# Graph attention on one core: the values computed by the same seven block products as queries and keys

**Profile.** One profiled execution on the slowest core, in us unless ns is written; L12 is line 12 of the kernel. 1 busy time (PEld: TensorE's weight loads), 2 busy tenths in 40 slices (PEclk: granted clock), 3 DMA queues, 4 the chain that ended last, 5 costly groups with the idle time before them and its releaser, 6 DMA issues.

```text
span 3426.8 us, 105565 instructions
## 1 busy us (share of the span) xinstructions
PE 3219.1 (94%) x44896; PEld 2384.0 (70%) x44896; DVE 2885.2 (84%) x3441; ACT 2163.2 (63%) x3632; POOL 2056.1 (60%) x1513
## 2 busy tenths in 40 slices
PE   7999999999997999999999999999999999999998
PEld 6777777777775666666666666666666666666666
DVE  6555455555557999999999999999999999999997
ACT  2111111111115778888888888888888888888885
POOL 3233333233233567877777777777777777777765
PEclk9999999999998999999999999999999999999999
DMA  4445445445454556666666666565665566656554
GB/s 153 130 129 165 128 140 157 121 144 138 112 154 133 147 159 174 179 177 169 185 171 178 173 182 174 169 186 167 179 182 168 175 174 187 170 167 186 158 143 129
DMA packets 385366, 549.09 MB, mean 160 GB/s; under 512 B 194176, under 2 KB 194176, under 8 KB 384896
## 3 DMA queue, kind: packets, MB, share of 16 engines
q1 hardware_dynamic: 384896, 542.35, 56.2%
HBM read 407.38 MB, written 134.74 MB: 158 GB/s over the span
## 4 chain that ended last, share of the span: by engine, by line
DVE 28%; issue 11%; PE 10%; POOL 8%; ACT 7%; DMA 1%; SPq 1%; DVEq 0%; POOLq 0%; ACTq 0%
DVE prob_t L1098 16%; DVE prob_all L1086 10%; ACT prob_all L976 4%; PE mixed L912 3%; PE score L880 3%; POOL qk_part L823 3%; PE mixed L896 2%; POOL att L786 2%; POOL att L789 1%; DMA x_res<-in_x_dram 1%; POOL z L800 1%; ACT att L996 1%; ACT att_odd L996 1%; DVE neg_max L1086 1%; SPq L683 1%
## 5 line engine op out<-in xcount | busy, mean ns | idle before, releaser
L976 ACT ACTIVATE prob_all<-prob_all,neg_max 128x1024 f32<-128x1024 f32 x1024 | 1170.6, 1144 | 207.6 <-DVE neg_max L1086 203.8
L1086 DVE CUSTOM_DVE_ANT_0 prob_all<-score,mask 128x1024 f32<-128x1024 f32 x1024 | 1197.2, 1203 | 26.2 <-PE score L880 25.8
L1098 DVE STREAM_TRANSPOSE prob_t<-prob_all 128x2048 f32<-128x2048 f32 x512 | 1180.6, 2306 | 1.3 <-ACT prob_all L976 1.3
L896 PE MATMUL mixed<-prob_t,v_block 32*64 32x256 f32 x32768 | 984.4, 379 | 1.8 <-issue 1.1
L880 PE MATMUL score<-qk_part 64*128 64x512 f32 x6144 | 854.2, 409 | 131.9 <-DVE neg_max L1086 119.2
L896 PEld LDWEIGHTS mixed<-prob_t,v_block 32*64 32x64 f32 x32768 | 713.7, 131 | 237.1 <-issue 119.6
L880 PEld LDWEIGHTS score<-qk_part 64*128 64x128 f32 x6144 | 553.1, 185 | 420.1 <-DVE neg_max L1086 259.1
L823 POOL TENSOR_TENSOR qk_part<-qk_part 128x1536 fp32r<-128x1536 f32 x126 | 441.1, 3501 | 242.4 <-ACT qk_part L981 236.4
L265 POOL TENSOR_TENSOR x_lo<-mask,x_hi 128x1024 fp32r<-128x1024 f32 x64 | 155.9, 2448 | 589.7 <-ACT x_hi L338 589.7
L338 ACT ACTIVATE x_hi<-mask 128x1024 fp32r<-128x1024 f32 x64 | 66.3, 1060 | 579.4 <-DVE mask L412 384.8
L800 POOL TENSOR_TENSOR z<-z,x_res 128x512 f32<-128x512 f32 x120 | 154.5, 1288 | 266.5 <-ACT z L1007 252.4
(11 more groups left out here) (95 smaller groups left out, 3934.3 us busy)
## 6 DMA issues: line engine op xcount, KB each, us to landing
v_block<-v_all SPq DMA_DIRECT2D x1024, 96.0 KB, 2.2
qk_all<-out_qk SPq DMA_DIRECT2D x256, 256.0 KB, 3.0
adj_in<-in_adj_dram SPq DMA_DIRECT2D x128, 512.0 KB, 5.4
qk_part<-qk_all SPq DMA_DIRECT2D x256, 256.0 KB, 4.4
x_raw<-in_x_t_dram SPq DMA_DIRECT2D x32, 1024.0 KB, 7.9
v_all<-out_v SPq DMA_DIRECT2D x512, 64.0 KB, 1.9
qk_part<-qk_all SPq DMA_DIRECT2D x256, 128.0 KB, 2.9
v_block<-v_all SPq DMA_DIRECT2D x512, 64.0 KB, 3.3
```

Source lines behind the costliest of these rows:

```text
L896: last = nc.tensor.matmul(mixed[cols, i, 0:QT * BLK], v_block[rows, 2 * j + odd, :], prob_t[rows, u % 2, 0:2 * FJ, :, :] .rearrange("p (e ...
L976: nc.scalar.activation(prob(b, t, e), prob(b, t, e), ACT.Exp, bias=neg_max[:, t % RING, e:e + 1], scale=-1.0, accum_out=row_sum[:, u % 2, ...
L1086: nc.vector.tensor_tensor_reduce(out=prob(b, t, e), in0=score[e][:, :], in1=mask[:, par ^ (t // STEPS), t % T + T * e, :], scale=-SCALE / ...
L1098: nc.vector.transpose(prob_t[:, u % 2, 0:2 * FJ, t % T, :].rearrange("p (e j) r -> p e j r", e=2), prob_all[:, first:second + 1:second - f ...
```

**Old kernel.**

- time, median of 3 runs: 3430.19 us (3426.2 to 3435.21)
- profiled execution: its own time / its span: 3428.56 us / 3426.8 us
- busy over the span: TensorE, VectorE, ScalarE, GpSimd: 94%, 84%, 63%, 60%
- granted TensorE clock, mean: 0.994
- first matmul of `project`, first matmul of `attend`: 12.5 us, 1039.8 us
- last matmul of `project` starts at about: 1035 us

**Computes.**

```python
def _L0_gnn_ref(inputs, adj, Wq, bq, Wk, bk, Wv, bv, Wo, bo):
    bs, n, _ = inputs.shape                      # 16, 1024, 512; 8 heads of 64
    q = (inputs @ Wq + bq).reshape(bs, n, N_HEADS, HEAD_DIM)
    k = (inputs @ Wk + bk).reshape(bs, n, N_HEADS, HEAD_DIM)
    v = (inputs @ Wv + bv).reshape(bs, n, N_HEADS, HEAD_DIM)
    logits = jnp.einsum('bqhd,bkhd->bhqk', q, k) / np.sqrt(HEAD_DIM)
    mask = (adj > 0)[:, None, :, :]
    logits = jnp.where(mask, logits, NEG_INF)
    attn = jax.nn.softmax(logits, axis=-1)
    out = jnp.einsum('bhqk,bkhd->bqhd', attn, v).reshape(bs, n, EMBED_DIM)
    out = out @ Wo + bo
    return jax.nn.relu(out)

x = _layernorm(x + _L0_gnn_ref(x, adj, ...), axis=-1)
```

**Change tried.**

- V is computed with channels on the partitions, as Q and K are, by the same seven products: a step now has six tiles (two each for Q, K, V) of six matmuls, and V0 and V1 are gone, and with them the x block B12. The tiles go round a ring of eight banks.
- VectorE writes a finished V tile with its bias back into its PSUM bank, and then transposes it there in 32 x 32 blocks into the SBUF buffer `v_out`, which has one copy. It is stored by one transfer a step, in runs of 4 KB, where 32 transfers a batch in runs of 256 bytes were used. The host orders the columns of Wv and bv so that `v_all` keeps its layout.
- x is loaded by transfers that ScalarE issues, after the last x block of the batch is split; three slots hold split x blocks instead of five.
- 21 weight blocks instead of 14 and the separate Wv are prepared, interleaved, before the first batch; GpSimd makes Wv's sums.
- Output tiles of Q and K go round a ring of four buffers.

`attend` is not changed.

```diff
     A11, A12, S4, A22, S1, S2, S3 = range(7)
...
-    X_RING = 5
...
-    STEP_M1, STEP_M2, STEP_M6, STEP_V0, STEP_M7, STEP_M5, STEP_M4, STEP_M3, STEP_V1 = range(STEPS)
...
+    B11, B21, T2, T3, T1, T4, B22 = X_ITEMS = range(7)
+    X_RING = 3
+    TILES = 6
+    QK_TILES = 4
+    BANKS = 8
+    OUT_RING = 4
+    STEP_M1, STEP_M2, STEP_M6, STEP_M7, STEP_M5, STEP_M4, STEP_M3 = STEPS = range(7)
+    FACTOR = (A11, A12, S2, S3, S1, A22, S4)
+    OUTS = {STEP_M2: (0, 0), STEP_M5: (2, 1), STEP_M4: (2, 0), STEP_M3: (0, 1)}
+    OUT_STEPS = tuple(OUTS)
     W_SUMS, X_SUMS = (S1, S2, S4, S3), (T2, T3, T1, T4)
-    W_ORDER = (A11, A12, S2, S3, S1, A22, S4)
+    W_ORDER = tuple((c, n) for c in (A11, A12, S2, S1) for n in range(3)) + ((S3, 0), (S4, 0), (S3, 1), (S3, 2)) + \
+        tuple((A22, n) for n in range(3)) + ((S4, 1), (S4, 2))
...
-        wv_lo = sb("wv_lo", [P, KD, D], F32R)
...
+        w_hi = sb("w_hi", [P, 7, 3, 2, 2 * P], F32R)
+        w_lo = sb("w_lo", [P, 7, 3, 2, 2 * P], F32R)
+        bias = sb("bias", [P, 3, PAIRS], F32)
         x_raw = sb("x_raw", [P, KD, N], F32)
         x_hi = sb("x_hi", [P, X_RING, 2, HALF], F32R)
         x_lo = sb("x_lo", [P, X_RING, 2, HALF], F32R)
         u2 = sb("u2", [P, TILES, HALF], F32)
         u3 = sb("u3", [P, TILES, HALF], F32)
...
-        out_v = sb("out_v", [P, V_RING, D], F32)
...
-        bank = [ctx.enter_context(nc.psum_tensor(f"bank{n}", [P, HALF], F32)) for n in range(2 * TILES)]
+        out = sb("out", [P, OUT_RING, HALF], F32)
+        v_out = sb("v_out", [P, FJ // 2, 2, BLK], F32)
+        w_raw = ((u3[:, 0:2, :], u3[:, 2:4, :]), (out[:, 0:2, :], out[:, 2:4, :]),
+                 (u3[:, 4:6, :], v_out[:, :, :, :].rearrange("p (k j) a r -> p k (j a r)", k=2)))
+        spare = [mask[:, n, :, :].rearrange("p q n -> p (q n)").bitcast(F32) for n in range(2)]
+        w_sums = (u2[:, 0:QK_TILES, :].rearrange("p j n -> p (j n)"), spare[1], spare[0])
+        bank = [ctx.enter_context(nc.psum_tensor(f"bank{n}", [P, HALF], F32)) for n in range(BANKS)]
...
+        def bank_of(b, step, j):
+            return bank[(filled_at(b, step, j) - 1) % BANKS][:, :]
...
+            def store(b, step):
+                chunk, half = OUTS[step]
+                for j in range(QK_TILES):
+                    which, m = j // 2, j % 2
+                    n = out_number(b, step, j)
                     emptied(sp, b, step, j)
...
-                    for a in range(KB):
-                        sp.dma_start(v_all[one(b), :, :, KB * tile + a, :].rearrange("o h c d -> c (o h) d"),
-                                     out_v[a * BLK:(a + 1) * BLK, tile % V_RING, :].rearrange("c (h d) -> c h d", h=HEADS)
-                                     ).then_inc(v_out[tile % V_RING], 16)
+                    sp.dma_start(qk_all[one(b), chunk + m, :, which, half * HALF:(half + 1) * HALF]
+                                 .rearrange("o p n -> p (o n)"), out[:, n % OUT_RING, :]).then_inc(out_done[n % OUT_RING], 16)
+                emptied(sp, b, step, TILES - 1)
+                sp.dma_start(v_all[one(b), 2 * chunk:2 * chunk + KB, :, half * FJ // 2:(half + 1) * FJ // 2, :]
+                             .rearrange("o h c j d -> (o h c) (j d)"), v_out[:, :, :, :].rearrange("p j a r -> p (j a r)")
+                             ).then_inc(v_stored, 16)
...
+            def load_w(which, w):
+                for k in range(2):
+                    sp.dma_start(w_raw[which][k], w[k * 2 * P:(k + 1) * 2 * P, :].rearrange("(k p) n -> p k n", p=P)
+                                 ).then_inc(w_in[which], 16)
+
+            load_w(0, wq)
+            load_w(1, wk)
+            load_w(2, wv)
...
+                store(b, STEP_M2)
+                store(b, STEP_M5)
+                if b >= BATCH - 2:
+                    load_qk(b - BATCH + 2)
+                store(b, STEP_M4)
+                if 1 <= b <= QT:
+                    load_adj(b - 1)
+                store(b, STEP_M3)
...
                     low_x(b, item)
+                    if b == 0 and item == B11:
+                        sum_w(nc.gpsimd, 2)
...
+            terms = [(i, l, k) for i, l in TERMS for k in range(2)]
             for b in range(BATCH):
...
+                for step in STEPS:
+                    c = FACTOR[step]
+                    pe.wait_ge(x_lo_done, b * len(X_ITEMS) + step + 1)
                     for j in range(TILES):
...
-                            items = V_HALF[step][1]
-                            terms = [(i, l, k) for i, l in TERMS for k in range(KD)]
...
-                                last = nc.tensor.matmul(to[j][:, :], x[i][:, place(b, items[k // 2]), k % 2, j * P:(j + 1) * P],
-                                                        wv_parts[l][:, k, :], start=n == 0, stop=n == len(terms) - 1)
+                        which, m = j // 2, j % 2
+                        before = filled_at(b, step, j) - 1 - BANKS
+                        if before >= 0:
+                            emptied(pe, before // TILES // len(STEPS), before // TILES % len(STEPS), before % TILES)
+                        if b == 0 and m == 0:
+                            pe.wait_ge(w_lo_done, W_ORDER.index((c, which)) + 1)
+                        for n, (i, l, k) in enumerate(terms):
+                            last = nc.tensor.matmul(bank_of(b, step, j), w[i][:, c, which, k, m * P:(m + 1) * P],
+                                                    x[l][:, place(b, step), k, :], start=n == 0, stop=n == len(terms) - 1)
                         last.then_inc(filled, 1)
...
+            def load_x(b, n):
+                if b:
+                    act.wait_ge(x_lo_done, b * len(X_ITEMS))
+                cols = slice(n * HALF, (n + 1) * HALF)
+                act.dma_start(x_raw[:, :, cols], xt[one(b), :, cols].rearrange("o (k p) n -> p (o k) n", p=P)
+                              ).then_inc(x_in[n], 16)
...
+            for n in range(2):
+                load_x(0, n)
+            for n, (c, which) in enumerate(W_ORDER):
+                high_w(c, which)
+                if n == 0:
+                    high_x(0, B11)
+                if n == 5:
+                    high_x(0, B21)
+            high_x(0, T2)
             act.wait_ge(bias_in, 48)
...
+            nc.scalar.activation(bias[:, 0, :], bias[:, 0, :], ACT.Copy, scale=SHRINK).then_inc(bias_done, 1)
             act.wait_ge(bias_done, 1)
...
             for b in range(BATCH):
                 for j in range(TILES):
                     copy_m1(b, j)
...
+                if b:
+                    high_x(b, T2)
+                for item in (T3, T1, T4, B22):
                     high_x(b, item)
                 if b + 1 < BATCH:
...
+                    for n in range(2):
+                        load_x(b + 1, n)
+                    for item in (B11, B21):
...
+                got = bank_of(b, step, j)
                 dve.wait_ge(filled, filled_at(b, step, j))
+                if step == STEP_M2:
+                    dve.wait_ge(act_emptied, b * TILES + j + 1)
+                else:
+                    dve.wait_ge(dve_emptied, dve_count(b, step - 1, j))
                 if step == STEP_M6:
...
                     nc.vector.tensor_tensor(u2[:, j, :], u2[:, j, :], got, ALU.add).then_inc(dve_emptied, 1)
...
+                    return
+                if step == STEP_M7:
                     nc.vector.tensor_tensor(u3[:, j, :], u2[:, j, :], got, ALU.add).then_inc(dve_emptied, 1)
...
-                        dve.wait_ge(v_out[tile % V_RING], (b * QT + tile) // V_RING * KB * 16)
-                    nc.vector.tensor_tensor(out_v[:, tile % V_RING, :], got, bias_v[:, :], ALU.add
...
+                    return
+                if step == STEP_M5:
+                    nc.vector.tensor_tensor(u2[:, j, :], u2[:, j, :], got, ALU.add).then_inc(u4_done, 1)
+                if which < 2:
+                    out_free(dve, b, step, j)
+                    to = out[:, out_number(b, step, j) % OUT_RING, :]
                 else:
...
+                    to = got
+                chunk = OUTS[step][0] + m
+                plus = bias[:, which, chunk:chunk + 1]
+                if step == STEP_M4:
+                    nc.vector.scalar_tensor_tensor(out=to, in0=u3[:, j, :], scalar=plus, in1=got, op0=ALU.add,
+                                                   op1=ALU.subtract).then_inc(dve_emptied, 1)
+                else:
+                    u = u3 if step == STEP_M5 else u2
+                    nc.vector.scalar_tensor_tensor(out=to, in0=got, scalar=plus, in1=u[:, j, :], op0=ALU.add,
+                                                   op1=ALU.add).then_inc(dve_emptied, 1)
+
+            def turn_v(b, step, j):
+
+                n = b * len(OUTS) + OUT_STEPS.index(step)
+                if n:
+                    dve.wait_ge(v_stored, n * 16)
+                dve.wait_ge(dve_emptied, dve_count(b, step, j))
```

(124 more changed lines are left out.)

148 lines of the change are left out of this document (9 added, 139 removed).

**After the run.** The edit saved 2.4% of the run time.

The changed kernel takes 3348.36 us (median of 4 runs, 3347.93 to 3349.98) against 3428.9 us before, a ratio of 0.9763 (95% interval 0.9746 to 0.978): 80.5 us less, almost twice the forecast gain and 16 us under the range. Against the 13 later runs of the kernel before, which the experiments are compared with (3426.4 us), it is 78.0 us less. The profiled execution has a span of 3348.2 us.

What follows compares the result with a forecast made beforehand. TensorE was taken to bound the projection, where the change acts. 3430 - 45 (fewer matmuls) + 3 (last turns and store) = 3388 us; a few old waits disappear, so 3386 us, range 3364 to 3408.

Steps and rivals of the forecast that it cites:

- TensorE sets the pace of the projection: Projection, first 1,036 us: TensorE busy for 371.8 of 380 us, VectorE for 52% and GpSimd for 31%.
- the twelve matmuls come off the path: Projection: 252 instead of 264 matmuls a batch, 2.8 us less each, 45 us over 16 batches.
- VectorE has room for the new work: Projection, each batch: evictions 31.5, sums 8.7 and turns 4.6 us make 45 of 59 us, still under TensorE.
- A turn out of PSUM: VectorE's transposes, eight a batch: estimated at a quarter of a 128x2048 transpose, 0.58 us each, 4.6 us.
- the strongest rival of the forecast: One v_out buffer and twelve operations in M5 cost 4 us more per batch, giving 3450 us; slower in all 0.04.
- the T4 chain: After M7's last eviction: T4's sums, high and low part, about 8.0 us, must fit into M5's 8.4 us.
- I allow the 1.6 us of waiting per batch to remain.: Projection: of 63.4 us a batch 1.6 is waiting, assumed to stay, some for T4 instead of the old waits.
- at 0.234 us each: Projection: time per matmul from 371.75 / 1589, putting a batch's 264 matmuls at 61.8 us.
- the ends: Projection's start, taken as even, and its end, where last turns and store add about 3 us.
- The preparation of 21 weight blocks instead of 14: Start of the projection: more weight blocks against an unstarved second step, taken as even.
- The 3 us for the last turns and the last store: End of the projection: the last two turns and a 512 KB store add about 3 us.
- The attention stage: After the projection: forecast as unchanged, with no term in the sum.

**Why the predicted gain was too small.**

**The main cause.** The forecast was 3386 us (3364 to 3408), 44 us less than before; the kernel became 80.5 us faster and takes 3348.4. The traces of the two kernels, 78.6 us apart, say where it went. 42 us are the 12 matmuls that no batch computes any more, as forecast (45 for 16 batches). Another 25 us are a wait of TensorE once a batch, which the new place of the x loads removed, and 16 us a shorter pitch (the time from one matmul's start to the next) of all matmuls; 5 us were lost again at and behind the end of the projection. With the x loads alone moved from SyncE's queue to ScalarE's in the kernel before, it took 3402.5 us instead of 3426.4. With the x blocks alone moved by 32 bytes in the changed kernel, it took 3362.1 us instead of 3348.4.

**Right: TensorE sets the pace of the projection, and the twelve matmuls come off the path.** In a stretch of the projection from 540 to 920 us it is busy for 380.0 of 380 us after the change, so each matmul less is worth its pitch.

**Right: VectorE has room for the new work.** The forecast was 45 us a batch, or 76%; it is busy for 266.7 of 380 us, 70%. A turn out of PSUM took 0.69 us, not the 0.58 taken from a quarter of a larger transpose out of SBUF. VectorE waits for the single `v_out` buffer 15 times, 59.7 us in all and up to 4.5 us at a time, and no wait of TensorE follows. So the strongest rival of the forecast, that this buffer and VectorE's work would hold TensorE up for 4 us more in every batch, did not come.

**Right: the T4 chain is the tight place.** From the last eviction of M7 over the sums and the high part to the low part of the x block T4, which M4 needs, it was put at 8.0 us, to fit into M5's 8.4 us. It takes 8.0 us (348.92 to 356.92 us in one batch). At 229 ns M5 has only 8.2 us; the low part is ready 0.05 us before M4's first matmul, the weight load waits for it, and M4's second matmul comes about 0.11 us late, in each of the batches 1 to 15, 1.6 us in all. With the pitch at 233.3 ns (x blocks moved by 32 bytes) it was ready 0.2 us before, and there was no delay. M4 begins with the second row here, where a pair takes 0.58 us instead of 0.46:

```profile
start us, us, engine line op out<-in xcount [idle before <-releaser]
...
356.50 0.62 PE L304 MATMUL bank<-x_hi,w_lo 128*128 128x512 f32 x2
356.97 0.74 PE L304 MATMUL bank<-x_hi,w_hi 128*128 128x512 f32 x2
357.55 0.63 PE L304 MATMUL bank<-x_lo,w_hi 128*128 128x512 f32 x2
```

**Wrong: "I allow the 1.6 us of waiting per batch to remain."** This was the largest error, 25 us. The wait was measured but not followed to its cause. In the trace of the kernel before, VectorE stood still for 10.3 us in the stretch looked at, because M5's stores, which free the output buffers, were issued only after SyncE's wait for the x blocks, 5.4 us late, and behind 2 MB of x, beside which the first took 9.1 us to land. The diff moved those loads to ScalarE, which the prediction did not price, and with that M5's stores went out ahead of them. With the loads alone moved in the kernel before, the waits of all batches went at once, 0 left of 26.7 us. The Trainium skill (DMA: Bandwidth & Descriptors, section "Queues, rings and completion order") says that SyncE and ScalarE have a row of rings each on the same 16 DMA engines, and that each engine consumes a ring in order. The trace shows the part on the shared engines: 256 KB stores, 3.0 us in the median of all, took 8.2 to 9.5 us when issued just behind the x loads in the same queue, and still 6.6 to 8.4 us when the loads were in ScalarE's queue (7.7 to 9.0 in the changed kernel). So most of that delay is not the place in the ring. The second queue helped because it let the stores be issued ahead of the loads.

**Wrong: "at 0.234 us each".** The saved matmuls were priced by their rate in the kernel before, and the 252 that stay were taken to keep it. That rate is not a constant of their shape. With the same shapes and the full granted clock in both, it fell from 233.3 to 229.0 ns, worth 16 us (14.7 net of the delay ahead of M4). What sets it was shown in the changed kernel by moving buffers alone: x moved by 32 bytes, 233.3 ns; weights moved by 32 bytes, 233.3 ns; both moved, 229.0 ns. The diff does it by the way: one small bias buffer grew from 32 to 48 bytes a partition and was rounded to 64. The Trainium skill (TensorE: Matmul & The Clock Gate, section "Back-to-back issue gap") gives for a single matmul spacing 512 / 2.4 + 2.5 = 216 ns; both pitches measured here, of matmuls with a weight load each, lie above it, and the measurement decides.

**Half right: the ends.** The preparation of 21 weight blocks instead of 14 was taken as even against an earlier second step. Batch 1 starts at 84.5 us in both kernels, though batch 0 computes 12 matmuls less, so the start lost the 2.8 us that these should have given. The 3 us for the last turns and the last store were 0.7. The attention stage, whose code is unchanged, took 4.1 us longer in the profiled run (2391.1 against 2387.0). That is no more than it varies: in the profiled runs of all eight kernels, which share its code, it took 2384.6 to 2391.1 us, and 2386.9 in the changed kernel with x moved. What makes it vary stays open.

**The sum that the traces give.** The span before, the 12 matmuls, the wait, the pitch, the end of the projection, the attention stage: 3426.8 - 42.0 - 25.1 - 16.3 + 0.7 + 4.1 = 3348.2 us.

**Open.** With the x blocks of the kernel before moved so that both factors lie at multiples of 64, the V steps of the old scheme stayed at 233.3 ns, and Q and K steps next to them fell to either pitch. A fitting distance alone is thus not enough there. Whether the exchange of roles (x blocks as the stationary factor) or the addresses of Wv's parts make this was not tried. That the changed kernel has 229 ns throughout because it has no V steps is likely by this, and not shown.

**What to carry to other kernels.**

A small wait that recurs once per iteration on the limiting engine should be traced to its end before a change is priced: here a bracket named TensorE, while the culprit was a store issued behind a wait and a large load. Letting the stores that free buffers go out ahead of the bulk loads, which a second queue made possible, was worth more than half as much as the saved arithmetic. The second queue does not keep the loads from slowing a store that is issued behind them.

A faster matmul gains little while such a wait is there: a mean pitch of 231.6 instead of 233.3 ns shortened batches 1 to 15 of the kernel before by 1.1 us, and nearly the same fall by 6.2 us once the wait was gone. Where TensorE is the limit, look at the distance of its two factors in the partition; 32 bytes were worth 14 us in 3350.

**What the runs showed of the hardware.**

- In the changed kernel an fp32r matmul of 128 x 128 by 512 columns with its own weight load, back to back at the full granted clock, started every 229.0 ns with the two factors a multiple of 64 bytes apart, and every 233.3 ns with 32 bytes more or less between them (1.9%), whichever of the two was moved. With both moved it was 229.0 ns again.
- In the kernel before with aligned x blocks, the V steps (x blocks stationary, weights streamed) stayed at 233.3 ns, and between them the pitch had two values and held one of them from one V step to the next: about 229 or 233.3 ns for 72 or 96 matmuls in a row.
- A store of 256 KB issued within about 3 us behind 2 MB of loads landed after 8.2 to 9.5 us in the same queue and after 6.6 to 8.4 us from another queue (7.7 to 9.0 in the changed kernel), against 3.0 us in the median of all stores.
- In the kernel before with aligned x blocks, the granted clock fell to 1.2 GHz for 3.4 us (matmuls 427 ns apart) right behind two waits in which 2.2 and 2.7 us lay between one matmul's start and the next. It did not fall behind one of 2.3 us.
- A 32 x 32 block transpose of 128 x 512 float32 out of PSUM took 690 ns, against 2305 ns for 128 x 2048 out of SBUF.
